# Feed-forward angles in turns from a second scaled eviction, and first products issued ahead of the decay products

### What is the reference?

```python
def _quantum_transform(hidden, theta, w_real, w_imag):
    imag = w_imag * jnp.sin(theta + hidden * 0.1)
    quantum_phase = jnp.cos(theta) * w_real + jnp.sin(theta) * w_imag
    return hidden + quantum_phase * imag * 0.1
# hidden = x2 @ W1 + b1 (256 -> 1024);  out = relu(transform(hidden)) @ W2 + b2 (1024 -> 256)
```

### What was edited?

`theta` is replaced in setup by (theta + 0.1 b1) / 2 pi. ScalarE evicts each group twice: first scaled by 0.1 / 2 pi with that bias, into `arg` (the angle in turns), then with the bias b1 into `hid` as before. VectorE's steps for an angle become one rounding (adding `MAGIC`) and one subtraction that leaves the negative fraction of a turn; the factor to radians, with its sign, moves into the sine's scale. The sines are issued between the evictions. The four groups use banks 3, 0, 1, 2. On every engine the decay work of the next batch comes after the feed-forward products: on TensorE between the first and the second products, on ScalarE after the sines, on VectorE after the activations. The decay sums move to banks 3 and 0, and the second products' results to banks 2 and 1.

`TURN_BELOW` is 6.283185 and `FFN_BANKS` is (3, 0, 1, 2). The core of the diff:

```diff
@@ -512,8 +514,8 @@
             def decays(b):
 
                 act.wait_ge(s["gsum_ps"], b + 1)
-                A(e_in[:].rearrange("p a c -> p (a c)"), bank[0][:, 0:2 * CH * H], ACT.Exp).then_inc(s["gsum_a"], 1)
-                A(e_out[:], bank[0][0:L, 2 * CH * H:3 * CH * H], ACT.Exp).then_inc(s["gsum_a"], 1)
+                A(e_in[:].rearrange("p a c -> p (a c)"), bank[3][:, 0:2 * CH * H], ACT.Exp).then_inc(s["gsum_a"], 1)
+                A(e_out[:], bank[3][0:L, 2 * CH * H:3 * CH * H], ACT.Exp).then_inc(s["gsum_a"], 1)
                 for q in range(4):
                     act.wait_ge(s["eseg_ps"], 4 * b + q + 1)
                     A(e_seg[:, 16 * q:16 * q + 16, :].rearrange("s c t -> s (c t)"), bank[4 + q][0:L, :], ACT.Exp).then_inc(s["eseg_a"], 1)
@@ -711,15 +713,32 @@
                 A(x2T.rearrange("p k t -> p (k t)"), bank[2][:], ACT.Copy).then_inc(s["x2T_a"], 1)
 
             def tail_ffn(b):
-                for q, bk in enumerate((3, 0, 1, 3)):
+                def evacuate(q):
+
+                    bk = FFN_BANKS[q]
                     act.wait_ge(s["hid_ps"], 4 * b + q + 1)
+                    for j in range(2):
+                        f = 2 * q + j
+                        ins = A(arg[:, f, :], bank[bk][:, T * j:T * j + T], ACT.Identity, bias=theta[:, f:f + 1], scale=0.1 / TWO_PI)
+                    ins.then_inc(s["turn_a"], 1)
                     for j in range(2):
                         f = 2 * q + j
                         ins = A(hid[:, f, :], bank[bk][:, T * j:T * j + T], ACT.Identity, bias=fb1[:, f:f + 1])
                     ins.then_inc(s["hid_a"], 1)
-                for q in range(4):
-                    act.wait_ge(s["rnd_v"], 16 * b + 4 * q + 4)
-                    A(rnd[:, 2 * q:2 * q + 2, :], arg[:, 2 * q:2 * q + 2, :], ACT.Sin).then_inc(s["sin_a"], 1)
+
+                def sine(q):
+
+                    act.wait_ge(s["rnd_v"], 8 * b + 2 * q + 2)
+                    A(rnd[:, 2 * q:2 * q + 2, :], arg[:, 2 * q:2 * q + 2, :], ACT.Sin, scale=-TURN_BELOW).then_inc(s["sin_a"], 1)
+
+                evacuate(0)
+                evacuate(1)
+                sine(0)
+                evacuate(2)
+                sine(1)
+                evacuate(3)
+                sine(2)
+                sine(3)
 
             def store(b):
                 act.wait_ge(s["x3_v"], 2 * b + 4)
@@ -750,8 +769,8 @@
                 part(b + 1, 5)
                 tail_values(b)
                 part(b + 1, 6, late=lambda: tail_x2(b))
+                tail_ffn(b)
                 decays(b + 1)
-                tail_ffn(b)
                 stage_kq(b + 1, 0)
                 part(b + 1, EARLY)
                 store(b)
@@ -835,11 +854,13 @@
                 pe.wait_ge(s["beta_v"], 2 * b + 2)
                 gflat = gdec[:].rearrange("m c h -> m (c h)")
                 NCH = CH * H
-                MM(bank[0][:, 0:NCH], cst["upto"][:], gflat, start=True, stop=True)
-                MM(bank[0][:, NCH:2 * NCH], ones[0:TOK, :], gflat, start=True, stop=True)
-                MM(bank[0][0:L, 2 * NCH:3 * NCH], cst["after"][:], gflat, start=True, stop=True).then_inc(s["gsum_ps"], 1)
+                if not first(b):
+                    pe.wait_ge(s["hid_a"], 4 * b - 2)
+                MM(bank[3][:, 0:NCH], cst["upto"][:], gflat, start=True, stop=True)
+                MM(bank[3][:, NCH:2 * NCH], ones[0:TOK, :], gflat, start=True, stop=True)
+                MM(bank[3][0:L, 2 * NCH:3 * NCH], cst["after"][:], gflat, start=True, stop=True).then_inc(s["gsum_ps"], 1)
                 for i in range(NHH):
-                    ins = MM(bank[1][0:L, 0:NCH], cst["spread"][:, L * i:L * i + L], beta[:, :, i, :], start=(i == 0), stop=(i == NHH - 1))
+                    ins = MM(bank[0][0:L, 0:NCH], cst["spread"][:, L * i:L * i + L], beta[:, :, i, :], start=(i == 0), stop=(i == NHH - 1))
                 ins.then_inc(s["norm_ps"], 1)
                 pe.wait_ge(s["gtab_p"], b + 1)
                 for q in range(4):
@@ -1194,25 +1215,21 @@
                 pe.wait_ge(s["x2T_a"], b + 1)
 
                 pe.wait_ge(s["w_in1"], weights(b, PARTS) if more else FIRST + ROUND * b + 16)
-                for q, bk in enumerate((3, 0, 1, 3)):
-                    if more and q in (1, 2):
-
-                        pe.wait_ge(*((s["gsum_a"], 2 * b + 4) if q == 1 else (s["beta_s_v"], b + 2)))
-                    if q == 3:
-
-                        pe.wait_ge(s["hid_a"], 4 * b + 1)
+                for q, bk in enumerate(FFN_BANKS):
                     for j in range(2):
                         f = 2 * q + j
                         for k in range(KC):
                             ins = MM(bank[bk][:, T * j:T * j + T], fw1[:, k, P * f:P * f + P], x2T[:, k, :], start=(k == 0), stop=(k == KC - 1))
                     ins.then_inc(s["hid_ps"], 1)
+
+            def tail_ffn_out(b, more):
                 pe.wait_ge(s["w_in0"], weights(b, PARTS + 1) if more else FIRST + ROUND * b + 16)
-                pe.wait_ge(s["hid_a"], 4 * b + 2)
+                pe.wait_ge(s["hid_a"], 4 * b + 4)
                 for q in range(4):
                     pe.wait_ge(s["act_v"], 4 * b + q + 1)
                     for t in range(TT):
                         for f in (2 * q, 2 * q + 1):
-                            ins = MM(bank[(2, 0)[t]][:, 0:D], arg[:, f, P * t:P * t + P], fw2[:, f, :], start=(f == 0), stop=(f == FT - 1))
+                            ins = MM(bank[(2, 1)[t]][:, 0:D], arg[:, f, P * t:P * t + P], fw2[:, f, :], start=(f == 0), stop=(f == FT - 1))
                         if q == 3:
                             ins.then_inc(s["x3_ps"], 1)
 
@@ -1245,8 +1263,9 @@
                 tail_values(b)
                 part(b + 1, 6, mid=lambda: tail_norm(b))
                 tail_x2(b)
+                tail_ffn(b, more)
                 decays(b + 1)
-                tail_ffn(b, more)
+                tail_ffn_out(b, more)
                 part(b + 1, EARLY)
                 finish(b + 1)
 
@@ -1298,6 +1317,10 @@
             v.wait_ge(s["setup_v"], 9)
             v.scalar_tensor_tensor(coef[:], turn[:, 0:FT], 0.1, w_im[:], ALU.mult, ALU.mult).then_inc(s["setup_v"], 1)
             v.wait_ge(s["setup_v"], 10)
+            v.scalar_tensor_tensor(theta[:], fb1[:], 0.1, theta[:], ALU.mult, ALU.add).then_inc(s["setup_v"], 1)
+            v.wait_ge(s["setup_v"], 11)
+            v.tensor_scalar(theta[:], theta[:], 1 / TWO_PI, None, ALU.mult).then_inc(s["setup_v"], 1)
+            v.wait_ge(s["setup_v"], 12)
             v.wait_ge(s["setup_p"], 1)
 
             v.tensor_copy(R[L:P, :, L:P], ident[L:P, L:P].unsqueeze(1).to_broadcast([TOK, H, TOK]))
@@ -1346,7 +1369,7 @@
             def decays(b):
 
                 v.wait_ge(s["norm_ps"], (CH + 1) * b + 1)
-                v.tensor_copy(beta_s[:], bank[1][0:L, 0:CH * H]).then_inc(s["beta_s_v"], 1)
+                v.tensor_copy(beta_s[:], bank[0][0:L, 0:CH * H]).then_inc(s["beta_s_v"], 1)
 
             def finish(b):
 
@@ -1615,26 +1638,35 @@
                 layer_norm(b, 1, [bank[t][:, 0:D] for t in range(TT)], x1b, x2, s["x2_v"], (s["x2_ps"], 2 * b + 1), s["x1b_p"])
 
 
-            def tail_ffn(b):
+            def tail_ffn(b, more):
                 def activate(q):
                     v.wait_ge(s["sin_a"], 4 * b + q + 1)
+                    v.wait_ge(s["hid_a"], 4 * b + q + 1)
                     for f in (2 * q, 2 * q + 1):
                         v.scalar_tensor_tensor(hid[:, f, :], rnd[:, f, :], coef[:, f:f + 1], hid[:, f, :], ALU.mult, ALU.add).then_inc(s["q_v"], 1)
                     v.wait_ge(s["q_v"], FT * b + 2 * q + 2)
                     v.tensor_scalar(arg[:, 2 * q:2 * q + 2, :], hid[:, 2 * q:2 * q + 2, :], 0.0, None, ALU.max).then_inc(s["act_v"], 1)
 
+                def fraction(q):
+
+                    qs = slice(2 * q, 2 * q + 2)
+                    v.wait_ge(s["turn_a"], 4 * b + q + 1)
+                    v.tensor_scalar(rnd[:, qs, :], arg[:, qs, :], MAGIC, None, ALU.add).then_inc(s["rnd_v"], 1)
+                    v.wait_ge(s["rnd_v"], 8 * b + 2 * q + 1)
+                    v.scalar_tensor_tensor(arg[:, qs, :], rnd[:, qs, :], MAGIC, arg[:, qs, :], ALU.subtract, ALU.subtract).then_inc(s["rnd_v"], 1)
+
+                fraction(0)
+                fraction(1)
                 for q in range(4):
-                    v.wait_ge(s["hid_a"], 4 * b + q + 1)
-                    for f in (2 * q, 2 * q + 1):
-                        v.tensor_scalar(arg[:, f, :], hid[:, f, :], 0.1, theta[:, f:f + 1], ALU.mult, ALU.add).then_inc(s["arg_v"], 1)
-                    v.wait_ge(s["arg_v"], FT * b + 2 * q + 2)
-                    turns_off(arg[:, 2 * q:2 * q + 2, :], rnd[:, 2 * q:2 * q + 2, :], s["rnd_v"], 16 * b + 4 * q)
-                    if q > 0:
-                        activate(q - 1)
-                activate(3)
+                    activate(q)
+                    if q < 2:
+                        fraction(q + 2)
+                if more:
```

(12 more changed lines are left out.)

### What did one profiled run look like?

The page is one execution under the profiler, slowest core; times in us unless marked ns, Lnnn a source line. Parts: engine busy times, 40 slices in busy tenths (PEclk is TensorE's granted clock), DMA queues, the critical chain, the costliest instruction groups (busy, mean ns, idle before and its releaser), DMA issues.

```text
span 5053.2 us, 169112 instructions
## 1 busy us (share of the span) xinstructions
PE 4291.3 (85%) x67680; PEld 3651.9 (72%) x67680; DVE 3466.0 (69%) x9700; ACT 2740.0 (54%) x7381; POOL 2063.7 (41%) x2135
## 2 busy tenths in 40 slices
PE   7988979888798887988879888798887988879796
PEld 5876758677686776867768677686776867768685
DVE  5776667767577675776756867567675776756775
ACT  4655646556365554655546555465554655546463
POOL 4524335253352533525334253342533526244261
PEclk8988979888798887988879888798887988979888
DMA  3010110101102011010110101101011020110100
GB/s 111 12 62 24 38 56 12 65 21 45 48 12 69 16 46 48 14 67 16 46 48 14 67 16 46 48 14 67 16 46 48 14 77 6 52 42 22 63 4 20
DMA packets 42313, 197.12 MB, mean 39 GB/s; under 512 B 5744, under 2 KB 20352, under 8 KB 20864
## 3 DMA queue, kind: packets, MB, share of 16 engines
q1 hardware_dynamic: 37120, 181.31, 10.6%
q10 hardware_dynamic: 4352, 4.20, 0.2%
HBM read 181.29 MB, written 4.19 MB: 37 GB/s over the span
## 4 chain that ended last, share of the span: by engine, by line
PE 62%; issue 19%; DVE 8%; ACT 6%; POOL 5%; DMA 1%; SPq 0%; POOLq 0%; DVEq 0%; ACTq 0%
PE bank L819 11%; PE bank L901 6%; PE bank L994 5%; PE bank L1002 5%; PE bank L1041 4%; PE bank L935 4%; PE bank L1023 3%; PE bank L853 2%; PE bank L1033 2%; PE bank L1014 2%; PE bank L1166 2%; PE bank L883 2%; DVE co L1339 2%; PE bank L974 2%; PE bank L977 1%
## 5 line engine op out<-in xcount | busy, mean ns | idle before, releaser
L819 PE MATMUL bank<-xT,w_part 128*128 128x256 f32 x4096 | 1020.0, 411 | 54.6 <-DVE co L1339 52.4
L819 PEld LDWEIGHTS bank<-xT,w_part 128*128 128x128 f32 x4096 | 841.6, 208 | 204.7 <-DVE co L1339 67.0
L1339 DVE SCALAR_TENSOR_TENSOR co<-bank,conv_w,co 128x253 f32<-128x253 f32 (+2 forms) x2016 | 796.1, 469 | 43.5 <-ACT co L495 43.5
L495 ACT ACTIVATE co<-bank,conv_w 128x256 f32<-128x256 f32 x896 | 365.2, 482 | 480.6 <-PE bank L819 480.1
L316 POOL TENSOR_TENSOR x_both<-x_both 128x512 f32<-128x512 f32 x112 | 141.9, 1267 | 845.2 <-ACT x_both L507 845.2
L935 PE MATMUL bank<-desk 32*32 32x64 f16 (+1 forms) x15360 | 279.0, 192 | 160.0 <-POOL desk L345 57.1
L563 ACT ACTIVATE desk<-bank 96x256 f16<-96x256 f32 x512 | 192.9, 377 | 385.1 <-PE bank L935 383.0
L935 PEld LDWEIGHTS bank<-desk 32*32 32x32 f16 x15360 | 202.3, 96 | 239.0 <-issue 209.3
L901 PE MATMUL bank<-space 128*96 128x128 f32 x1536 | 277.3, 339 | 114.0 <-issue 72.4
L1427 DVE STREAM_TRANSPOSE desk<-desk 96x256 f16<-96x256 f16 x512 | 223.4, 436 | 184.0 <-ACT desk L563 177.3
L422 POOL TENSOR_TENSOR rs_y<-lnr,minus_half 128x2 f32<-128x2 f32 x48 | 33.6, 699 | 733.3 <-DVE lnr L1555 733.3
(11 more groups left out here) (247 smaller groups left out, 10575.7 us busy)
## 6 DMA issues: line engine op xcount, KB each, us to landing
w_part<-in_w_parts SPq DMA_DIRECT2D x160, 1024.0 KB, 4.9
x_both<-in_x SPq DMA_DIRECT2D x16, 256.0 KB, 2.8
x_tok<-in_x SPq DMA_DIRECT2D x16, 256.0 KB, 2.7
out_x<-x ACTq DMA_DIRECT2D x16, 256.0 KB, 2.5
ctx_sb<-in_ctx SPq DMA_DIRECT2D x16, 77.0 KB
w_o<-in_w_o SPq DMA_DIRECT2D x1, 1024.0 KB, 4.9
xwq<-in_xwq SPq DMA_DIRECT2D x1, 512.0 KB, 5.8
xwk<-in_xwk SPq DMA_DIRECT2D x1, 512.0 KB, 6.1
```

The source lines that it names most:

```text
L495: ins = A(co[:, i, :], src[:, j, :], ACT.Copy, scale=conv_w[:, i, CONV - 1:CONV])
L819: ins = MM(bank[4 + q][:, T * j:T * j + T], w_part[e][:, k, o:o + DH], xT[:, k, :], start=(k == 0), stop=(k == KC - 1))
L1339: v.scalar_tensor_tensor(o, src[:, j, 0:T - late_by], conv_w[:, tile, k:k + 1], o, ALU.mult, ALU.add).then_inc(s["tap_v"], 1)
```

### How fast was the old version?

| | before |
|---|---|
| median of 3 runs | 5045.81 us (5034.06 to 5066.8) |
| the profiled execution's own time | 5054.99 us |
| its span | 5053.2 us |
| mean granted TensorE clock | 0.857 |
| TensorE matmul busy | 4291.3 us (85%) |
| VectorE busy | 3466.0 us (69%) |
| ScalarE busy | 2740.0 us (54%) |
| GpSimd busy | 2063.7 us (41%) |
| chain that ended last | TensorE 62%, issue 19%, VectorE 8%, ScalarE 6%, GpSimd 5% |

### Faster or slower?

New time over old: 0.9729, so faster.

The changed kernel takes 4911.3 us (median of 4 runs, 4907.8 to 4919.7) against 5048.0 us before (4 runs, 5034.1 to 5066.8): a ratio of 0.9729 with a 95% interval of 0.9704 to 0.9755, or 137 us off. The forecast was 4903 us.

The account below looks back on a forecast made before the run. The prediction took TensorE, working in program order, to bound the feed-forward stage. Near 9 us times 15 iterations plus 5 in the last gave 140 us off, for a forecast of 4903 us, range 4860 to 4955.

Parts of the forecast that it names:

- Waiting for VectorE's activations costs the second products 142.1 us.: Feed-forward block before the change: TensorE's second products were read as waiting 142.1 us for VectorE's activations over the run.
- The first products start as soon as the input is turned, and take 8.9 us.: Feed-forward block, first iteration: TensorE's first products start at 367.24 instead of 374.26 us and take 8.89 us.
- The decay products cost 5 to 8.5 us where they are now, the second products 7.07.: TensorE after the first products: decay set 5 to 8.5 us, then 32 second products 7.07; gate projection at 388 to 392.
- VectorE keeps up, TensorE bounds the stage.: Feed-forward stage: VectorE needs 2.8 us a group, 11.2 for four, ending near 385, so TensorE sets the end.
- 9 us in each of 15 iterations, and 5 us in the last batch.: Feed-forward stage: 7 to 10.5 us saved per iteration, near 9 times 15, plus about 5 in the last: 140 us.
- What follows moves up with it.: Work after the feed-forward stage: claimed to start earlier by what the stage saves; no separate size given.
- The way to slower: ScalarE reloads its functions between evictions and sines.: Reloads on ScalarE, late decay exponentials delaying the gate projection, its half speed: about 5120 us; slower by over 1%: 0.03.

### Why was the prediction right?

**The main cause is the order.** With the new order and banks alone, and the old angles, the kernel took 4917.1 us on one chip (0.9746 of the time before) and 4951.5 on another (0.9796). The whole change took 0.9729 in its first runs and 0.9718 beside the second of these, the new angles alone 0.9831. Side by side, the order alone took 113 us off and the whole change 147. The feed-forward stage, from the turned input to the last gate eviction, was 39.60 us before, 31.30 with the order alone, 33.36 with the angles alone and 29.85 with both. The decay products and their waits for the convolutions stood ahead of the chain of eviction, angle, sine and activation, which left TensorE waiting later; now they fill that wait. TensorE's second products, whose matmuls waited 96.4 us for activations in the run before, no longer wait for them at all.

- *Waiting for VectorE's activations costs the second products 142.1 us.* That reading was too large: the figure adds the idle time before the weight loads, which run beside the matmuls, and the matmuls alone waited 96.4 us. It is no term of the forecast's sum.
- *The first products start as soon as the input is turned, and take 8.9 us.* In the first iteration they started 0.05 us after it instead of 7.0, and took 8.64.
- *The decay products cost 5 to 8.5 us where they are now, the second products 7.07.* Both were mis-sized, in opposite directions: 4.7 us at a granted clock of 1.00, and 8.82 us at 0.80. The sum held: 22.0 us from the turned input to the next batch's gate projection, against 20.8 to 24.8. That the two errors cancelled is luck.
- *VectorE keeps up, TensorE bounds the stage.* The double-width scalar_tensor_tensor, the second of an angle's two steps, took 0.69 us, not the 0.95 allowed for it (row below), and VectorE was done 16.1 us after the turned input (17.8 forecast), 6 us ahead of the gate projection. Doing each rounding twice left the time at 0.9733 of before; issuing the wide decay products twice brought it to 0.9859. The angles' half of the change matters only down to TensorE's own sum: 1.5 to 2.0 us per iteration on top of the order, not the 6.2 that it gives by itself. The forecast gave one sum for both and didn't say this.

```profile
L1656 DVE SCALAR_TENSOR_TENSOR desk<-desk x64: 691/692/694, 367.4 to 4897.0; 128x512 f32<-128x512 f32 x64
```

- *9 us in each of 15 iterations, and 5 us in the last batch.* The stage gave 9.75; the last batch 2.1, since TensorE's clock was low there. Its second products wait 3.6 us until the last group is evicted, as their results go to that group's bank, and then took 9.80 us at a granted clock of 0.73. With the wide decay products issued twice, the last batch has the same instructions: its second products waited the same 3.6 us, took 7.14 us at 1.00, and the last batch gave 5.1 us (31.2 to 26.0). With the angles alone it gave 5.8 (31.2 to 25.4). So the 5 us were of the right size at the higher clock, and the lower one, which the forecast's sum left out, took some 3 of them. The second products of the last batch, with the wait for the eviction in brackets, and the window over them (the granted clock is the third figure from the end), in the changed kernel and then with the wide decay products issued twice:

```profile
4896.47 9.80 PE L1232 MATMUL bank<-w_part,desk 128*128 128x256 f32 x32 [3.63 <-ACT desk L726]
4896.47:4906.27 9.80, 9.80 (x32) 7.82 (x32) 4.04 (x10) 1.05 (x2) 0.00 (x0) 0.73 0.00 0
```

```profile
4952.40 7.14 PE L1233 MATMUL bank<-w_part,desk 128*128 128x256 f32 x32 [3.63 <-ACT desk L726]
4952.40:4959.54 7.14, 7.14 (x32) 5.97 (x32) 4.04 (x10) 1.05 (x2) 0.00 (x0) 1.00 0.00 0
```

- *What follows moves up with it.* Nearly. Between one stage and the next it took 271.52 us instead of 270.72, which takes 12 of 146 us back. That need not come from the change: the recurrence, which lies in this time, differs by 0.6 and 1.3 us between two traces of one kernel. The forecast sum of 140 us (4903 is 3 us lower than it gives from 5045.8) came out at 137 between the medians. So close a fit is partly luck: in the profiled pair the stage gave 146, and the last batch 2 instead of 5, 12 went back, and 5 came from ahead of the first feed-forward stage, where the forecast has nothing: 141 in all.
- *The way to slower: ScalarE reloads its functions between evictions and sines.* It didn't. One load stands ahead of the first sine and none between the evictions and sines after it; what is new is one load for the decay exponentials in each iteration, 1.28 us. The 5120 us of that way are not added up in the forecast, and no run shows them. The rows of the sines' load after the change (line 732: 16 loads for 64 sines), and of the exponentials' load before (line 515) and after (line 517):

```profile
L732 ACT ACT_TABLE_LOAD  x16: 1283/1283/1283, 369.4 to 4891.0; - x16
```

```profile
L515 ACT ACT_TABLE_LOAD  x1: 1283/1283/1283, 81.7 to 81.7; - x1
```

```profile
L517 ACT ACT_TABLE_LOAD  x16: 1283/1283/1283, 82.9 to 4639.6; - x16
```

In the first iteration the exponentials ended at 380.3 us, 4 us before the gate projection, at 384.49, needed their banks:

```profile
378.29 2.05 ACT L521 ACTIVATE desk<-bank 96x512 f32<-96x512 f32 x4
```

The Trainium skill, on the page "ScalarE: Activation LUTs", section "Table sets: the hidden batching unit", says that cheap functions such as identity are in every set; the trace agrees, with no load at the evictions of the two groups that stand between the sines in each batch.

### What carries over to other kernels?

Where one engine works in program order and a later stage waits for a long chain through other engines, issue the head of that chain first and put independent work into the wait: here that alone gave 8.3 us of a 39.6 us stage, against 6.2 us for shortening the chain itself. Before shortening the chain as well, add up what the in-order engine has left to do; below that sum a shorter chain gives nothing. Results that go to the bank of the last group wait for the last eviction, which shows where nothing else fills the time (3.6 us in the last batch here).

### What was not expected of the hardware?

TensorE's granted clock fell in stretches without idle time. In the first iteration of the changed kernel the second products ran at 0.80 (8.82 us where the same shape takes 7.07 at 1.00) directly behind 4.7 us of products over 32 rows that ran at 1.00. With the wide 32-row products issued twice, the pairs of records grew from 1.02 to 1.91 us in the middle of their row, with TensorE busy throughout; the clock of that stretch was 0.54, nearly all of it at the lower of the two levels, 1.2 GHz.

The recurrence, which follows the stage (from its last gate eviction to the turned x of the next batch) and which no variant touches, moved by up to 4 us per iteration, and the granted clock moved with it. Mean granted clock in the two 8 us windows from 120 to 136 us after the last gate eviction and over the whole recurrence, over 14 iterations, and the recurrence's mean time:

| | clock 120 to 128, 128 to 136 us | clock of the whole | recurrence |
|---|---|---|---|
| wide decay products twice | 0.94, 0.96 | 0.871 | 171.6 us |
| order alone, two traces | 0.78, 0.85; 0.92, 0.81 | 0.863; 0.859 | 172.5; 173.8 us |
| before | 0.77, 0.77 | 0.855 | 174.2 us |
| angles alone | 0.78, 0.72 | 0.856 | 174.9 us |
| whole change, two traces | 0.79, 0.67; 0.79, 0.69 | 0.857; 0.855 | 175.0; 175.6 us |
| rounding twice | 0.77, 0.66 | 0.853 | 175.6 us |

Over the 112 single recurrences of these eight traces, time and clock of the whole go together with a correlation of -0.93. The time between the stages hides part of a variant's effect: in the profiled pair the wide decay products issued twice added 101 us (15 x 6.73) to the stages, and the time between them took 52 back (15 x 3.45), so that the span grew by 53 us (63 between the medians). What sets the clock there was not tried, nor whether the variants have a part in it or chance alone.
